# Attention row maxima written with their sign turned, and q scaled at its copy out of PSUM

## Chip, cores and metric

One core of a Trainium2 chip runs the whole program. The metric is the device time of one execution in microseconds (us), as the median of several runs. Times inside the program come from one profiled execution.

## What is computed

Four layers on x of shape [2, 1024, 128], all in fp32, each adding to x: a Mamba block (selective scan with 256 channels and 16 states), a feed-forward block, an attention block, and the feed-forward block again. The change touches the attention alone:

```
q = x @ W_query;  k = x @ W_key;  v = x @ W_value        # x is normalised first, 128 columns each
scores = einsum('bie,bje->bij', q, k) / sqrt(128)
attn   = softmax(scores, axis=1)                          # over i, the query's index
out    = einsum('bij,bie->bje', attn, v)
```

The softmax runs over the query's index i. The kernel therefore keeps a key tile of 128 keys j on the partitions and all 1024 queries i in the free dimension, so that a row of a tile is one softmax.

## The kernel before

The program is written by hand, engine by engine, with semaphores for every hand-over. PE is TensorE, DVE is VectorE, ACT is ScalarE, POOL is GpSimd.

**Order of the work.** The Mamba scan takes 32 states (16 states in each of 2 channel halves) per chunk of 512 tokens, and there are two chunks per batch. Per state and half, ACT writes a decay (L663), DVE multiplies an input row (`drive`, L948) and scans 512 tokens (`scan`, L965), POOL multiplies by the output row (L505), and PE sums the products (`y_sum`, L1313). PE also spreads the input rows over the partitions (`b_row`, L1307), for which DVE's L948 waits. The scan of batch 0 comes first, then the feed-forward block of batch 0, then the scan of batch 1 with the attention of batch 0 laid beside it, then a long feed-forward stretch, the attention of batch 1 by itself, and a last feed-forward stretch.

**Attention of batch 0, beside the scan of batch 1.** The scan's loop has 32 turns m. The table `KEY = (4, 7, 10, 14, 17, 21, 24, 27)` says at which turn each of the 8 key tiles J starts: PE's scores at turn KEY[J] (`scores`, L1410), DVE's `row_max` one turn later, ACT's `probabilities` (L717) two turns later, together with PE's transposes of them (`turn_probs`, L1421), then ACT's copies (L724, L727) and DVE's reciprocal of the sums (`invert_sum`, L1069), and PE's product with v (`p_v`, L1430) and DVE's addition to x (`add_attention`, L1075) with the next tile. On DVE all of it stands in one queue with the scan: after the two scans of a turn comes `row_max`, and the `drive` of the next turn behind it. After turn 17 DVE also gates the first chunk's result (`gate`, L984), and PE's next `y_sum` waits for that.

**Attention of batch 1.** PE, ACT and DVE run through the 8 key tiles with two sets of buffers. A turn of PE's queue is the transposes of tile J (L1421), the scores of tile J+2 (L1410) and the product with v of tile J (L1430). DVE takes the maxima of tile J+2 while PE is at that product, ACT the exponentials of J+2. DVE also makes half of the copies of the transposes (L1206).

**The pieces that the change touches.** `row_max` reduces 128x1024 scores in PSUM to one maximum per row (`mx`, L1061), waits for it on the same engine, and multiplies it by -1/sqrt(128) into `negm` (L1063):

```
dve.wait_ge(scores_ready, J + 1)
v_.tensor_reduce(mx[:, par:par + 1], flat(ps[:, bank:bank + 2, :]), AX_X, ALU.max).then_inc(mx_ready, 1)
dve.wait_ge(mx_ready, J + 1)
v_.tensor_scalar(negm[:, par:par + 1], mx[:, par:par + 1], -QK, None, ALU.mult).then_inc(negm_ready, 1)
```

`probabilities` waits for `negm_ready` and computes exp(QK * score + negm) over 128x1024, with the row sums as a second output. `qkv_copies` has ACT copy q, k and v of half a batch out of PSUM by `copy_out` (L585, 128x512 each), q and k into the tile `du`; this is done four times.

Of the kernel before, what the change touches and what calls it, by code (L numbers as in the profile page):

```python
# [13 lines left out]
ALU = mybir.AluOpType  # L14
ACT = mybir.ActivationFunctionType
AX_X = mybir.AxisListType.X
# [3 lines left out]
P = 128  # L20
# [13 lines left out]
QK = float(1.0 / np.sqrt(D))  # L34
# [73 lines left out]
HT = TILES // 2  # L108
# [50 lines left out]
def build(nc, hidden, norm_w, w_in, conv_w, w_x, w_dt, b_dt, a_log, d_param, w_out,  # L159
          w_q, w_k, w_v, w1, b1, phases, q_real, q_imag, w2, b2, out):  # L160
    with ExitStack() as ctx:
        def sb(name, shape, dt=F32):
            return ctx.enter_context(nc.sbuf_tensor(name, shape, dt))

        def sem(name):
            return ctx.enter_context(nc.semaphore(name))
# [63 lines left out]
        state = sb("state", [P, STEPS])  # L230
        y2 = sb("y2", [P, EH, CH])
        rsum = sb("rsum", [P, 2])
        mx = sb("mx", [P, 2])
        negm = sb("negm", [P, 2])
        rinv = sb("rinv", [P, 2])

# [12 lines left out]
        vt = ebuf[:, :].rearrange("p (i d) -> p i d", d=D)  # L249

        def qT(b):
            return du[:, b, 0, :]

        def kT(b):
            return du[:, b, 1, :]

        bc_dram = nc.dram_tensor("bc_scratch", [BATCH, 2 * NST, SEQ], F32, kind="Internal").ap()
        ps = ctx.enter_context(nc.psum_tensor("ps", [P, 8, CH], F32))
# [23 lines left out]
        side_copied = sem("side_copied")  # L282
# [34 lines left out]
        out_read = sem("out_read")  # L317
        scores_ready = sem("scores_ready")
        mx_ready = sem("mx_ready")
        negm_ready = sem("negm_ready")  # L320
        probs_ready = sem("probs_ready")
        rinv_ready = sem("rinv_ready")
        pT_in_psum = sem("pT_in_psum")
# [35 lines left out]
        def flat(ap):  # L359
            return ap.rearrange("p a t -> p (a t)")  # L360

        def cols(k):

            return slice(k % NCH * CH, (k % NCH + 1) * CH)
# [196 lines left out]
        def _(act):  # L561
            chain = Chain(act, act_chain)
            s = nc.scalar
# [7 lines left out]
            def silu_sin_tables():  # L571
                s.preload_act_table_set("silu_and_others")

            def copy_out(use, dsts, bias=None, func=None, uses=1):

                for t, dst in enumerate(dsts):
                    w = FIRST[use] + t
                    act.wait_ge(side_filled, w + 1)
                    src = ps[:, BANK[w], :]
                    if func is not None and bias is None:  # L580
                        s.activation(dst, src, func).then_inc(side_copied, 1)
                    elif func is not None:
                        s.activation(dst, src, func, bias=bias).then_inc(side_copied, 1)
                    else:
                        s.copy(dst, src).then_inc(side_copied, uses)  # L585
# [121 lines left out]
                        silu_sin_tables()  # L707

            def qkv_copies(b, h):
                copy_out(("qkv", (b, h)), [qT(b)[:, cols(h)], kT(b)[:, cols(h)], flat(vt[:, h * HT:(h + 1) * HT, :])])  # L710

            def probabilities(J, par, bank, reuse):
                act.wait_ge(negm_ready, J + 1)
                if reuse:
                    act.wait_ge(pT_in_psum, (J - reuse) * 2 + 2)
                    act.wait_ge(rinv_ready, J - reuse + 1)
                s.activation(pm[:, par, :], flat(ps[:, bank:bank + 2, :]), ACT.Exp, bias=negm[:, par:par + 1],  # L717
                             scale=QK, accum_out=rsum[:, par:par + 1]).then_inc(probs_ready, 1)

            def pT_copy(J, par, low, high, reuse):  # L720
                act.wait_ge(pT_in_psum, J * 2 + 1)
# [40 lines left out]
            for m in range(2 * NST):  # L762
# [13 lines left out]
                J = key_tile_at(m, 2)  # L776
                if J is not None:
                    probabilities(J, 0, SIDE, 1 if J else 0)
                J = key_tile_at(m, 3)
# [24 lines left out]
            for i in range(0, TILES // 2 - 1):  # L804
                for par in range(2):
                    J = i * 2 + (TILES + par)
# [14 lines left out]
        def _(dve):  # L821
            chain = Chain(dve, dve_chain)
            v_ = nc.vector
# [234 lines left out]

            def row_max(J, par, bank):
                dve.wait_ge(scores_ready, J + 1)  # L1060
                v_.tensor_reduce(mx[:, par:par + 1], flat(ps[:, bank:bank + 2, :]), AX_X, ALU.max).then_inc(mx_ready, 1)  # L1061
                dve.wait_ge(mx_ready, J + 1)
                v_.tensor_scalar(negm[:, par:par + 1], mx[:, par:par + 1], -QK, None, ALU.mult).then_inc(negm_ready, 1)  # L1063

            def invert_sum(J, par, reuse):
                dve.wait_ge(probs_ready, J + 1)
# [92 lines left out]
            for m in range(2 * NST):  # L1159
# [12 lines left out]
                J = key_tile_at(m, 1)  # L1172
# [410 lines left out]
```

## Time and profile before

| | |
|---|---|
| median of 3 runs | 467.49 us (466.95 to 469.21) |
| the profiled execution, its own time | 466.86 us |
| its span, first to last instruction | 465.1 us |
| DVE busy | 378.2 us, 81% of the span |
| PE busy | 377.9 us, 81% |
| ACT busy | 254.6 us, 55% |
| POOL busy | 258.5 us, 56% |
| mean granted TensorE clock | 0.928 of full speed |
| row maxima (L1061) | 16 instructions |
| scale and sign of the maxima (L1063) | 16 instructions |

The time outside the span is 1.8 us. A busy share is an average over stages: an instruction is worth its time only in a stage where its engine is the one that is waited for. Busy PE counts matmuls at either clock level.

### The profile page before, as it was taken

Reading aid. Unit: us, or ns where it says so; the run is one execution under the profiler, and the core shown is the slowest. Engines: PE = TensorE matmul, PEld = TensorE weight load, DVE = VectorE, ACT = ScalarE, POOL = GpSimd, SP = SyncE. Lnnn points to the kernel's source line nnn. Section 1 sums busy time; section 2 is a strip of 40 time slices with the busy share of each in tenths; the row PEclk is TensorE's granted clock in tenths of the full one; section 3 lists DMA queues with packets and bytes.
Section 4 is the critical chain, followed back from the end, with each engine's and each line's share of the span. In section 5 each row is a group of like instructions: output and inputs, shape, how many; then the busy total and the mean of one; then the engine's idle time right before and its main releaser. Section 6 shows DMA issues by size and latency. Waiting matters only on the chain. (4 is left out here: it accounts for less than half of the span.)

```text
span 465.1 us, 4869 instructions
## 1 busy us (share of the span) xinstructions
PE 377.9 (81%) x1392; PEld 217.3 (47%) x1392; DVE 378.2 (81%) x645; ACT 254.6 (55%) x443; POOL 258.5 (56%) x259
## 2 busy tenths in 40 slices
PE   1959979978884995778799959998978877799794
PEld 0414434433431444554355425653646564577663
DVE  5989989997896998698999996999965983456465
ACT  2265678544556476554656643554565773434472
POOL 4818857765594992158777863778653505000530
PEclk9979979998899898779999988998999999999987
DMA  6235413460041233001212240000000000000001
GB/s 188 66 105 165 144 49 138 136 177 5 0 134 52 91 99 90 1 0 47 90 45 92 86 95 1 1 1 0 2 0 0 24 0 23 1 1 1 0 1 46
DMA packets 18027, 25.54 MB, mean 55 GB/s; under 512 B 2192, under 2 KB 7120, under 8 KB 18000
## 3 DMA queue, kind: packets, MB, share of 16 engines
q1 hardware_dynamic: 18000, 25.23, 17.9%
q8 instruction: 11, 0.18, 0.2%
q14 instruction: 16, 0.13, 0.1%
HBM read 23.92 MB, written 1.31 MB: 54 GB/s over the span
## 5 line engine op out<-in xcount | busy, mean ns | idle before, releaser
L505 POOL TENSOR_TENSOR prod<-hs,c_all 128x512 f32<-128x512 f32 x128 | 163.2, 1298 | 81.5 <-DVE hs L965 61.2
L1313 PE MATMUL ps<-prod,ident 128*128 128x512 f32 x256 | 131.6, 637 | 7.3 <-DVE y L984 6.2
L663 ACT ACTIVATE ps<-delta,a_sb 128x512 f32<-128x512 f32 x128 | 87.9, 691 | 73.7 <-DVE hs L965 73.1
L965 DVE TENSOR_TENSOR_SCAN hs<-ps,state,dbu 128x512 f32<-128x512 f32 x64 | 78.2, 1264 | 8.2 <-issue 7.7
L965 DVE TENSOR_TENSOR_SCAN hs<-ps,dbu 128x512 f32<-128x512 f32 x64 | 74.3, 1205 | 6.1 <-ACT ps L663 2.8
L1313 PEld LDWEIGHTS ps<-prod,ident 128*128 128x128 f32 x256 | 51.0, 202 | 57.8 <-issue 40.5
L948 DVE TENSOR_TENSOR dbu<-ps,du 128x512 f32<-128x512 f32 x112 | 72.0, 678 | 4.0 <-PE ps L1307 3.1
L456 POOL TENSOR_TENSOR rstd<-var_eps,minus_half 128x4 f32<-128x4 f32 (+1 forms) x15 | 16.8, 1121 | 98.2 <-DVE var_eps L830 93.7
L1307 PE MATMUL ps<-b,bsel 96*128 96x512 bf16 x64 | 26.1, 408 | 34.6 <-DVE dbu L948 32.6
L1377 PE MATMUL ps<-w_sb,u 128*128 128x128 f32 x256 | 40.5, 308 | 14.1 <-DVE u L1028 14.0
L1377 PEld LDWEIGHTS ps<-w_sb,u 128*128 128x128 f32 x256 | 36.9, 217 | 25.4 <-DVE u L1028 21.5
L1363 PE MATMUL ps<-xnT,w_sb 128*128 128x512 f32 x64 | 37.2, 680 | 7.2 <-ACT xnT L585 4.2
L1022 DVE SCALAR_TENSOR_TENSOR u<-delta,coef,ps 128x512 f32<-128x512 f32 x32 | 23.8, 745 | 14.4 <-ACT delta L694 14.0
L1430 PEld LDWEIGHTS ps<-ebuf,delta 128*128 128x128 f32 x256 | 30.9, 192 | 8.6 <-issue 8.6
L1061 DVE TENSOR_REDUCE mx<-ps 128x1 f32<-128x1024 f32 x16 | 19.4, 1212 | 17.7 <-PE ps L1410 17.7
L1272 PE MATMUL ps<-xnT,wconv 128*128 128x512 f32 x64 | 33.0, 649 | 0.7 <-ACT xnT L585 0.7
L1430 PE MATMUL ps<-ebuf,delta 128*128 128x128 f32 x256 | 31.3, 275 | 2.0 <-issue 2.0
L1410 PE MATMUL ps<-du 128*128 128x512 f32 x64 | 32.4, 630 | 0.7 <-ACT du L585 0.7
L1307 PEld LDWEIGHTS ps<-b,bsel 96*128 96x128 bf16 x64 | 6.3, 99 | 56.1 <-DVE dbu L948 49.6
L717 ACT ACTIVATE zs<-ps,negm 128x1024 f32<-128x1024 f32 x16 | 17.8, 1117 | 24.7 <-DVE negm L1063 24.7
L1014 DVE SCALAR_TENSOR_TENSOR s2buf<-s2buf,sbuf_ 128x512 f32<-128x512 f32 x32 | 24.4, 761 | 8.0 <-ACT s2buf L690 8.0
L694 ACT ACTIVATE delta<-s2buf 128x512 f32<-128x512 f32 x32 | 20.1, 629 | 17.4 <-DVE s2buf L1014 17.4
(123 smaller groups left out, 515.0 us busy)
## 6 DMA issues: line engine op xcount, KB each, us to landing
c_all<-bc_scratch SPq DMA_DIRECT2D x32, 512.0 KB, 3.7
b_rows<-bc_scratch SPq DMA_DIRECT2D x4, 1024.0 KB, 8.4
out_dram<-x_tok SPq DMA_DIRECT2D x4, 256.0 KB, 2.3
x_tok<-ttn_a_hidden_states_dram SPq DMA_DIRECT2D x2, 256.0 KB, 3.3
hs<-in_L_attn_a_conv_w_dram SPq DMA_DIRECT2D x1, 512.0 KB, 5.1
x_tok<-ttn_a_hidden_states_dram SPq DMA_DIRECT2D x1, 512.0 KB, 4.2
w_sb<-in_L_ffn_W_dram SPq DMA_DIRECT2D x2, 256.0 KB, 3.8
win_sb<-in_L_attn_a_W_in_dram SPq DMA_DIRECT2D x1, 256.0 KB, 4.2
```

What stands on the lines that cost most here:

```text
L505: g.tensor_tensor(prod[:, sl, :], hs[:, sl, :], c_row, ALU.mult).then_inc(prod_ready, 1)
L663: s.activation(ps[:, DA + h, :], delta[:, b, h, c * CH:(c + 1) * CH], ACT.Exp, scale=a_sb[:, h, bass.ds(i * NPT + r, 1)]).then_inc(dA_read ...
L948: v_.tensor_tensor(dbu[:, (2 * r + h) % SLOTS, :], ps[:, BB, :], du[:, b, h, c * CH:(c + 1) * CH], ALU.mult)\
L965: v_.tensor_tensor_scan(hs[:, sl, :], ps[:, DA + h, :], dbu[:, sl, :], initial, ALU.mult, ALU.add)\
L1014: v_.scalar_tensor_tensor(part[:, sl, :], whole[:, sl, :], ROUND, turn[:, sl, :], ALU.subtract, ALU.subtract)\
L1272: ins = mm(ps[:, bank, :], wconv_v[:, tap, h, :], xnT[:, b, tap + c * CH:tap + (c + 1) * CH], start=(tap == 0), stop=(tap == KCONV - 1))
L1307: mm(ps[:, BB, :], flat(bsel[:, bass.ds(i * NPT + r, 1), :]), b3[:, b, c * CH:(c + 1) * CH], start=True, stop=True).then_inc(B_ready, 1)
L1313: mm(ps[:, YY + h, :], ident[:, :], prod[:, (2 * r + h) % SLOTS, :], start=is0(i) and r == 0, stop=True, skip_group_check=True).then_inc(y ...
L1363: mm(ps[:, UP[(U - first) % 3], :], w1_v[:, U % FC, :], xT_of(b)[:, cols(h)], start=True, stop=True).then_inc(hid_in_psum, 1)
L1377: ins = mm(ps[:, SUM[g_ % 2], i * D:(i + 1) * D], act_sb[:, U % SLOTS, i * P:(i + 1) * P], w2_sb[:, f, :], start=(f == 0 and i == 0), stop ...
L1410: ins = mm(ps[:, bank + t, :], kt, qT(b)[:, t * CH:(t + 1) * CH], start=True, stop=True)
L1430: ins = mm(ps[:, bank, 0:D], pT[:, par, i, :], vt[:, i, :], start=(i == 0), stop=(i == TILES - 1))
```

## The change

`row_max` becomes one instruction: the reduction writes its result with the sign turned, straight into `negm`. The tile `mx` and the semaphore `negm_ready` are gone, and so is DVE's wait on its own result. The factor 1/sqrt(128) no longer stands in the exponential. It is applied to q instead, at the four copies of q out of PSUM: these become an ACTIVATE with the function Identity, an immediate scale and no bias, where they were a COPY. The exponential's scale falls back to 1. On ACT the number and the order of the instructions stay, on DVE 16 instructions are gone and the rest keeps its order; PE, POOL and SP are unchanged.

```diff
-            def copy_out(use, dsts, bias=None, func=None, uses=1):
+            def copy_out(use, dsts, bias=None, func=None, uses=1, scales=(None,)):
...
-                    if func is not None and bias is None:
+                    if scales[t] is not None:
+                        s.activation(dst, src, ACT.Identity, scale=scales[t]).then_inc(side_copied, uses)
+                    elif func is not None and bias is None:
...
-                copy_out(("qkv", (b, h)), [qT(b)[:, cols(h)], kT(b)[:, cols(h)], flat(vt[:, h * HT:(h + 1) * HT, :])])
+                copy_out(("qkv", (b, h)), [qT(b)[:, cols(h)], kT(b)[:, cols(h)], flat(vt[:, h * HT:(h + 1) * HT, :])], scales=(QK, None, None))
...
-                act.wait_ge(negm_ready, J + 1)
+                act.wait_ge(mx_ready, J + 1)
...
                 s.activation(pm[:, par, :], flat(ps[:, bank:bank + 2, :]), ACT.Exp, bias=negm[:, par:par + 1],
-                             scale=QK, accum_out=rsum[:, par:par + 1]).then_inc(probs_ready, 1)
+                             accum_out=rsum[:, par:par + 1]).then_inc(probs_ready, 1)
...
                 dve.wait_ge(scores_ready, J + 1)
-                v_.tensor_reduce(mx[:, par:par + 1], flat(ps[:, bank:bank + 2, :]), AX_X, ALU.max).then_inc(mx_ready, 1)
-                dve.wait_ge(mx_ready, J + 1)
-                v_.tensor_scalar(negm[:, par:par + 1], mx[:, par:par + 1], -QK, None, ALU.mult).then_inc(negm_ready, 1)
+                v_.tensor_reduce(negm[:, par:par + 1], flat(ps[:, bank:bank + 2, :]), AX_X, ALU.max, negate=True).then_inc(mx_ready, 1)
```

## Rows read from the trace of the kernel before

**Rows 1.** Windows: start:end us, length, busy us (x instructions), PEclk, DMA share, GB/s.

```profile
core 0: us, PE busy (x) PEld busy (x) DVE busy (x) ACT busy (x) POOL busy (x), PEclk, DMA share, GB/s
226.00:334.20 108.20, 96.90 (x375) 54.38 (x374) 102.87 (x148) 55.77 (x106) 77.69 (x66) 0.94 0.14 39
334.20:388.00 53.80, 42.27 (x203) 31.00 (x201) 40.40 (x89) 34.41 (x56) 24.43 (x36) 0.97 0.04 11
388.00:434.00 46.00, 40.40 (x238) 29.58 (x239) 21.09 (x55) 20.47 (x34) 6.49 (x15) 1.00 0.00 1
```

**Rows 2.** Groups by line: xcount, busy us, mean ns, idle before and its releaser.

```profile
L1061 DVE TENSOR_REDUCE mx<-ps 128x1 f32<-128x1024 f32 x16 | 19.4, 1212 | 17.7 <-PE ps L1410 17.7
L717 ACT ACTIVATE zs<-ps,negm 128x1024 f32<-128x1024 f32 x16 | 17.8, 1117 | 24.7 <-DVE negm L1063 24.7
L1063 DVE TENSOR_SCALAR negm<-mx 128x1 f32<-128x1 f32 x16 | 2.5, 153 | 0.6
```

**Rows 3.** Timeline of DVE, 236 to 242 us (start us, us, what, idle before).

```profile
236.69 2.33 DVE L965 TENSOR_TENSOR_SCAN hs<-ps,dbu 128x512 f32<-128x512 f32 x2
238.93 1.21 DVE L1061 TENSOR_REDUCE mx<-ps 128x1 f32<-128x1024 f32 x1
240.18 0.15 DVE L1063 TENSOR_SCALAR negm<-mx 128x1 f32<-128x1 f32 x1
240.26 1.29 DVE L948 TENSOR_TENSOR dbu<-ps,du 128x512 f32<-128x512 f32 x2
```

**Rows 4.** Waits of DVE, 216 to 334.3 us: total us, times, longest.

```profile
DVE mx L1061 <- PE ps L1410: 3.8, 1, 3.8
```

**Rows 5.** Timeline, 265 to 268 us: the fourth key tile.

```profile
265.18 1.29 DVE L948 TENSOR_TENSOR dbu<-ps,du 128x512 f32<-128x512 f32 x2
...
266.73 0.38 PE L1307 MATMUL ps<-b,bsel 96*128 96x512 bf16 x1
267.15 1.29 DVE L948 TENSOR_TENSOR dbu<-ps,du 128x512 f32<-128x512 f32 x2 [0.68 <-PE ps L1307]
```

**Rows 6.** Timeline, 275 to 283 us: PE behind the gate, the fifth key tile.

```profile
275.84 3.78 PE L1313 MATMUL ps<-prod,ident 128*128 128x512 f32 x4 [3.15 <-DVE y L984]
...
279.42 3.16 PE L1410 MATMUL ps<-du 128*128 128x512 f32 x4
...
282.61 1.23 DVE L1061 TENSOR_REDUCE mx<-ps 128x1 f32<-128x1024 f32 x1 [3.80 <-PE ps L1410]
282.63 1.88 PE L1313 MATMUL ps<-prod,ident 128*128 128x512 f32 x4
```

**Rows 7.** The windows view over that stretch, columns as in Rows 1.

```profile
275.80:282.40 6.60, 6.56 (x8) 2.63 (x9) 3.01 (x4) 1.38 (x2) 3.96 (x4) 0.53 0.00 0
```

**Rows 8.** The chain that ended last: start us, us, what.

```profile
333.02 1.19 DVE hs L965
...
427.81 0.16 DVE negm L1063
```

**Rows 9.** Timeline of PE, 396 to 407 us: attention of batch 1.

```profile
396.13 1.98 PE L1410 MATMUL ps<-du 128*128 128x512 f32 x4 [0.68 <-ACT du L585]
...
401.85 1.06 PE L1421 MATMUL ps<-ident,zs 128*128 128x128 f32 x8 [1.99 <-ACT zs L717]
...
406.25 1.04 PE L1421 MATMUL ps<-ident,zs 128*128 128x128 f32 x8
```

**Rows 10.** Timeline of ACT, 407 us: the end of an exponential.

```profile
407.13 0.19 ACT L717 ACTIVATION_READ_ACCUMULATOR zs<-ps,negm 128x1 f32 x1
```

**Rows 11.** Timeline, 430 to 431 us: the last but one key tile.

```profile
430.13 0.69 DVE L1206 COPY delta<-ps 128x512 f32<-128x512 f32 x1
...
430.93 2.02 PE L1430 MATMUL ps<-ebuf,delta 128*128 128x128 f32 x16 [1.75 <-issue]
```

**Rows 12.** Groups by line, 128x512 out of PSUM on ACT, columns as in Rows 2.

```profile
L685 ACT ACTIVATE sbuf_<-ps,b_turns 128x512 f32<-128x512 f32 x32 | 21.7, 679 | 9.0 <-PE ps L1363 8.9
...
L585 ACT COPY du<-ps 128x512 f32<-128x512 f32 x8 | 4.5, 584 | 4.3 <-PE ps L1399 4.3
...
L581 ACT ACTIVATE u<-ps 128x512 f32<-128x512 f32 x2 | 1.2, 598 | 6.0 <-PE ps L1272 6.0
```

More of the change, by code:

```diff
@@ L232, in build @@
         rsum = sb("rsum", [P, 2])
-        mx = sb("mx", [P, 2])
         negm = sb("negm", [P, 2])
@@ L319, in build @@
         mx_ready = sem("mx_ready")
-        negm_ready = sem("negm_ready")
         probs_ready = sem("probs_ready")
```

## Prediction

> **What bounds the kernel now.** I read the windows first, to see which engine is full in the two stages that hold an attention, then the groups of the lines that the change touches, then the timelines around them, and last the chain of waits.
>
> The attention of batch 0 lies beside the scan of batch 1, from 226 to 334.2 us. There DVE is busy 102.87 of 108.20 us, PE 96.90, POOL 77.69 and ACT 55.77 [rows 1]. DVE is the bound, and the waits say how tightly: its one large wait is 3.8 us, for the scores of the fifth key tile [rows 4]. An instruction taken from DVE's queue there moves what is behind it forward.
>
> The attention of batch 1 lies between 388 and 434 us. There DVE is busy 21.09 of 46.00 us and PE 40.40, at the full clock of 2.4 GHz [rows 1]. In the loop over its key tiles the transposes of PE start at 401.85 and again at 406.25 [rows 9], so that a turn takes 4.40 us. The second of them starts without an idle time ahead of it. PE is the bound, and what DVE saves there must show on PE to count.
>
> The chain of waits holds the last scans of DVE at 333.02 us [rows 8]. The feed-forward stretch, the attention of batch 1 and the end are downstream of them, so a gain that reaches the end of the scan is still there at the end of the program.
>
> **What the change removes, in batch 0.** L1063 takes 153 ns [rows 2], but the place it takes in DVE's queue is what counts. At the second key tile the reduction starts at 238.93 and runs 1.21 us; L1063 starts at 240.18, behind its wait for the reduction, and the next instruction, L948, at 240.26 [rows 3]. From the reduction's start to that of L948 it is 1.33 us. Without L1063 and the wait, how long is it? No row shows a reduction followed by anything else. The nearest is the pair ahead of it in the same queue: the scans start at 236.69 and run 2.33 us, to 239.02, and the reduction starts at 238.93, 0.09 us ahead of their recorded end [rows 3]. If L948 follows the reduction in this way, it starts 1.21 - 0.09 = 1.12 us behind the reduction's start, and a tile saves 1.33 - 1.12 = 0.21 us. The other bound is that L948 can't start before the point at which L1063 starts now, because something in the reduction itself holds the next one back: then a tile saves 240.26 - 240.18 = 0.08 us. I take 0.2, by the row that it is nearest to, since L948 waits for nothing of the reduction, as the reduction waits for nothing of the scan.
>
> This is where the notes on the chip speak against the change's second half, the wait that is gone. The Trainium skill, in VectorE: DVE Perf Modes, The DRAIN you can't avoid, says of eight copies with and without a semaphore behind each that "the semaphore costs nothing extra here". By that rule only the 0.08 us would be saved per tile, and the sum below would be 0.6 us in place of 1.4. The rows above speak for more: 0.09 us of overlap where there is no wait, and 0.04 us of gap (238.93 + 1.21 = 240.14 to 240.18) where there is one.
>
> Which of the eight tiles count? At the fourth, DVE goes on at 265.18 and then stands for 0.68 us until PE's L1307 of 266.73 has spread the next input row [rows 5]. PE had its own queue before it, so a gain of 0.2 us at this tile only lengthens that wait. It counts for nothing. At the fifth, DVE stands 3.80 us until 282.61 for the scores. That could swallow what the first tiles gave, but it does not: the scores stand on PE behind the sums that start at 275.84, and these had waited 3.15 us for DVE's gate L984 [rows 6]. DVE starts that row of waits itself, so it moves with DVE. The other seven tiles count: 7 x 0.2 = 1.4 us.
>
> **What it removes, in batch 1.** Nothing, I think. The exponential of a tile ends at 407.13 + 0.19 = 407.32 us [rows 10], while the next transposes start at 406.25 for the tile before it [rows 9]. Those that need it come one turn of 4.40 us later, at 410.65, so it has 3.3 us to spare. The chain of waits does go through L1063 at 427.81, with 0.16 us [rows 8]. But the product with v that comes next starts at 430.93, right behind DVE's copy L1206, which ends at 430.13 + 0.69 = 430.82 [rows 11]. That copy waits for the transposes and stands in DVE's queue behind work that waits for PE, so an earlier exponential opens a wait there. 0 us, with 0.2 as the upper bound.
>
> **What it adds.** The four copies of q become ACTIVATEs. A copy from PSUM takes 584 ns; an ACTIVATE without a bias takes 598 ns (L581), one with a bias from a tile 679 ns (L685) [rows 12]. The new one has no bias, so it takes 598: 0.014 us more, and 0.095 at most. One of the four is on the path: PE's scores at 396.13 stood 0.68 us for it [rows 9]. The other three have k's copy, v's matmuls or scan work behind or beside them. If that cover went, they would add 0.04 us together. 0.01 us, upper bound 0.4. The exponential costs the same with a scale of 1. The reduction with its sign turned has no row: I take it at its 1212 ns [rows 2], since the sign concerns the result of each row alone. Its bounds are that and one small instruction more inside it, 0.15 us, which is the cost of L1063.
>
> **Sum.** 466.86 - 1.4 + 0.01 = 465.5 us against the profiled execution's own time. The median of the three runs is 0.63 us above that execution, so the predicted median is 467.49 - 1.4 = 466.1 us. Under about 0.5% (2.3 us) a measurement of this kernel can't well be told from no change, so this counts as within it.
>
> **The rivals.**
> 1. The wait costs nothing and a tile saves 0.08 us: 7 x 0.08 = 0.6, time 466.9. For it: no row shows a reduction with a free follower. Against: the overlap in [rows 3].
> 2. All 16 tiles pay. ACT stood 24.7 us for L1063 over its exponentials [rows 2], which looks like a delay that any gain shortens. Then 16 x 0.2 = 3.2 us, time 464.3. Against: PE is full in batch 1, and its exponentials are early.
> 3. The clock. From 275.80 to 282.40 the granted clock is 0.53, about the level of 1.2 GHz, after PE had been idle for 3.15 us [rows 6, 7]. Four matmuls took 3.78 us and four more 3.16, where four of this form take 1.88 at 2.4 GHz: 3.78 + 3.16 - 2 x 1.88 = 3.2 us that DVE stood for. Everything before it moves by some 0.6 us. If the clock doesn't fall, or comes back half way, the kernel gains another 3.2 or 1.6 us: times 462.9 or 464.5. For it: the idle time is a matter of a few tenths. Against: the gate that makes PE idle is still there.
> 4. The other side, slower. The same thing happens at a place where it does not now: PE idles 1.99 us ahead of 401.85 [rows 9], and keeps the full clock behind it [rows 1]. If the new timing lets the clock fall there, the loop of batch 1, where PE is the bound, runs at half speed. A stretch like the 6.6 us of [rows 7] costs 3.3 us of PE's work; net 467.49 - 1.4 + 3.3 = 469.4. From 2.8 us of low clock on (half of it lost, 1.4) the kernel is slower than before, and from 7.4 us on by more than 0.5%.
> 5. The change doesn't do what it says: the turned sign costs inside the reduction what L1063 cost outside, and 467.5 stays; or it takes a second pass over the row, which adds 1.2 us to each of the seven tiles, net 467.5 - 1.4 + 8.4 = 474.5.
>
> **How the numbers follow.** Forecast 0.47 (465.8 to 466.4, by 0.21 us on eight tiles and 0.15 on seven); rival 1 0.15; rival 2 0.05; rival 3 0.15; rival 4 0.10, of which 0.04 over 0.5%; rival 5 0.08, of which 0.02 for the second pass. Faster by over 0.5% are rivals 2 and 3: 0.20. Slower by over 0.5%: 0.04 + 0.02 = 0.06. The rest, 0.74, is within. The range from 464.0 to 468.5 takes in the forecast, rivals 1 and 2, the half gain of the clock, the tie, and the small part of rival 4; it leaves out the full gain of the clock, the larger part of rival 4 and the second pass.
>
> **What would show it.** Right: a reduction of still about 1.21 us with L948 behind it at 1.12 us from its start; a copy of q of 0.60 us; the fifth tile's reduction some 0.6 us earlier against the start of the scan, with its wait for the scores still there; the last scans 1.4 us earlier; in batch 1 the turn of 4.40 us unchanged, and ACT waiting there for the reduction as before. Wrong: L948 at 1.25 us from the reduction's start (rival 1), turns in batch 1 shorter than 4.40 (rival 2), a granted clock that differs from [rows 7] in the stretch at 275 or from 1.00 in batch 1 (rivals 3 and 4), or a reduction of 1.36 us or 2.4 us (rival 5).

## The result and the profile after

The changed kernel took 463.45 us (median of 6 runs, 461.71 to 464.35), the kernel before 467.88 us (median of 6, 466.62 to 469.21). The ratio is 0.990, with a 95% interval of 0.987 to 0.993: faster by 4.4 us. The forecast was 466.1 us and no change that can be told; the range from 464.0 on missed the time by 0.55 us. A later set of 12 runs put the gain lower, at 2.8 us (below), which is still more than the 1.4 us of the sum. Ratios with an interval leave out runs more than 1.5% above the fastest of their kernel, which below are nine of the twelve of doubled and eight of the twelve of delay_after.

The profiled execution took 462.77 us, with a span of 460.9 us, 4.2 us under the one before. In its timeline of DVE, at the second key tile, the step looks like this (start us, us, what):

```profile
234.92 2.33 DVE L965 TENSOR_TENSOR_SCAN hs<-ps,dbu 128x512 f32<-128x512 f32 x2
237.17 1.20 DVE L1061 TENSOR_REDUCE negm<-ps 128x1 f32<-128x1024 f32 x1
238.28 1.28 DVE L948 TENSOR_TENSOR dbu<-ps,du 128x512 f32<-128x512 f32 x2
```

From the reduction's start to that of L948 it is 1.11 us, where it was 1.33 [rows 3]. The reduction takes no more time with its sign turned, and L948 starts 0.09 us ahead of its recorded end. The same timeline further on shows what came of it:

```profile
262.77 1.28 DVE L948 TENSOR_TENSOR dbu<-ps,du 128x512 f32<-128x512 f32 x2
264.98 1.29 DVE L948 TENSOR_TENSOR dbu<-ps,du 128x512 f32<-128x512 f32 x2 [0.94 <-PE ps L1305]
...
279.11 1.22 DVE L1061 TENSOR_REDUCE negm<-ps 128x1 f32<-128x1024 f32 x1 [2.47 <-PE ps L1408]
...
329.58 2.44 DVE L965 TENSOR_TENSOR_SCAN hs<-ps,state,dbu 128x512 f32<-128x512 f32 x2
```

Behind the fourth tile the wait for the input row has grown from 0.68 [rows 5] to 0.94 us: what that tile saved is waited off. The wait of the fifth tile is 2.47 us in place of 3.80 [rows 6], and that is no doing of DVE: q_only below has 2.47 us too, without the saving. The groups by line (xcount, busy us, mean ns, idle before) show the durations that the sum used:

```profile
L1061 DVE TENSOR_REDUCE negm<-ps 128x1 f32<-128x1024 f32 x16 | 19.3, 1212 | 18.0 <-PE ps L1408 18.0
...
L579 ACT ACTIVATE du<-ps 128x512 f32<-128x512 f32 x4 | 2.4, 592 | 2.1 <-PE ps L1397 2.1
L585 ACT COPY du<-ps 128x512 f32<-128x512 f32 x4 | 2.3, 579 | 4.0 <-PE ps L1397 4.0
```

1212 ns with the sign as without it [rows 2], and 13 ns between q's ACTIVATE and k's COPY. In the attention of batch 1, the timelines of PE and of ACT:

```profile
398.81 1.06 PE L1419 MATMUL ps<-ident,zs 128*128 128x128 f32 x8 [1.98 <-ACT zs L717]
...
403.21 1.04 PE L1419 MATMUL ps<-ident,zs 128*128 128x128 f32 x8
...
407.59 1.04 PE L1419 MATMUL ps<-ident,zs 128*128 128x128 f32 x8
```

```profile
407.26 1.11 ACT L717 ACTIVATE zs<-ps,negm 128x1024 f32<-128x1024 f32 x1 [2.70 <-DVE negm L1061]
```

The turns are 4.40 and 4.38 us, as before [rows 9]. Last, the windows (columns as in Rows 1) behind the gate, at the start of the feed-forward stretch, and at the projections of batch 1:

```profile
273.60:280.20 6.60, 6.53 (x12) 2.88 (x13) 4.13 (x6) 1.38 (x2) 3.94 (x4) 0.74 0.00 0
...
340.00:346.10 6.10, 3.91 (x28) 3.29 (x28) 5.46 (x13) 3.64 (x7) 0.00 (x0) 1.00 0.00 0
...
383.60:387.40 3.80, 3.74 (x5) 1.68 (x6) 0.72 (x6) 1.89 (x3) 2.60 (x6) 0.50 0.01 2
```

The first was at 0.53 before [rows 7], though PE had been idle for the same 3.15 us ahead of it in both profiles; the sums and the scores behind it took 2.77 and 2.83 us here, where they took 3.78 and 3.16 [rows 6]. Part of the difference is clock. The first tile's reduction came at 226.30 us here and at 227.60 before: 1.3 us of the 4.2 were there before DVE saved anything. Of what the change touches, only two of q's copies lie ahead of that point. Comparing two single profiles can't separate these.

### The profile page after: what moved, and what is told of

Its sections match the earlier page's. It is cut to its first block, busy times and chain, and to the rows that moved or that the text cites. A ratio compares the mean times of both kernels' runs of the same rounds, so it can differ in the third digit from the quotient of the medians.

```text
span 460.9 us, 4853 instructions
## 1 busy us (share of the span) xinstructions
PE 370.9 (80%) x1392; PEld 212.5 (46%) x1392; DVE 376.2 (82%) x629; ACT 254.6 (55%) x443; POOL 258.0 (56%) x259
## 4 chain that ended last, share of the span: by engine, by line
DVE 38%; PE 33%; ACT 13%; issue 11%; POOL 2%; DMA 1%; DVEq 0%; SPq 0%; ACTq 0%; POOLq 0%
DVE hs L965 17%; PE ps L1311 8%; DVE dbu L948 6%; ACT ps L663 6%; PE ps L1270 4%; PE ps L1408 4%; PE ps L1428 4%; DVE u L1022 3%; PE ps L1361 3%; DVE s2buf L1014 3%; ACT delta L694 2%; DVE stats L845 2%; PE ps L1375 2%; PE ps L1419 2%; POOL prod L503 1%
## 5 line engine op out<-in xcount | busy, mean ns | idle before, releaser
L1311 PE MATMUL ps<-prod,ident 128*128 128x512 f32 x256 | 126.4, 614 | 7.9 <-DVE y L984 6.2
L948 DVE TENSOR_TENSOR dbu<-ps,du 128x512 f32<-128x512 f32 x112 | 71.9, 677 | 4.4 <-PE ps L1305 3.8
L1311 PEld LDWEIGHTS ps<-prod,ident 128*128 128x128 f32 x256 | 48.6, 194 | 56.8 <-issue 35.7
L1375 PE MATMUL ps<-w_sb,u 128*128 128x128 f32 x256 | 39.0, 300 | 15.0 <-DVE u L1028 14.7
L1375 PEld LDWEIGHTS ps<-w_sb,u 128*128 128x128 f32 x256 | 35.6, 210 | 26.8 <-DVE u L1028 22.4
L1061 DVE TENSOR_REDUCE negm<-ps 128x1 f32<-128x1024 f32 x16 | 19.3, 1212 | 18.0 <-PE ps L1408 18.0
L1270 PE MATMUL ps<-xnT,wconv 128*128 128x512 f32 x64 | 31.8, 629 | 0.7 <-ACT xnT L585 0.7
```

The costliest lines, as they stand in the source:

```text
L948: v_.tensor_tensor(dbu[:, (2 * r + h) % SLOTS, :], ps[:, BB, :], du[:, b, h, c * CH:(c + 1) * CH], ALU.mult)\
L1270: ins = mm(ps[:, bank, :], wconv_v[:, tap, h, :], xnT[:, b, tap + c * CH:tap + (c + 1) * CH], start=(tap == 0), stop=(tap == KCONV - 1))
L1311: mm(ps[:, YY + h, :], ident[:, :], prod[:, (2 * r + h) % SLOTS, :], start=is0(i) and r == 0, stop=True, skip_group_check=True).then_inc(y ...
L1375: ins = mm(ps[:, SUM[g_ % 2], i * D:(i + 1) * D], act_sb[:, U % SLOTS, i * P:(i + 1) * P], w2_sb[:, f, :], start=(f == 0 and i == 0), stop ...
```

## The experiments

The times of one kernel are spread, for before from 463.9 to 470.4 us, and go in part with the mean granted clock of the run. So I compare means over all runs of a kernel, each with the mean of the kernel before from the same set of measurements. A mean of 12 runs has a standard error of 0.3 to 0.7 us (the spread of its runs over the root of 12), of 1.0 to 1.2 for doubled and delay_after, and one of 6 runs 0.6 to 0.9; two means can be told apart from about twice that on.

| kernel | runs | mean us | before, same set | difference | mean clock |
|---|---|---|---|---|---|
| before_again | 12 | 468.1 | 467.2 | +0.9 | 0.935 |
| q_only | 12 | 467.6 | 467.2 | +0.4 | 0.936 |
| max_only | 12 | 464.7 | 467.2 | -2.4 | 0.940 |
| after_again | 12 | 464.4 | 467.2 | -2.8 | 0.942 |
| wait_kept | 12 | 465.9 | 466.4 | -0.5 | 0.936 |
| batch0_new | 12 | 463.8 | 466.4 | -2.6 | 0.941 |
| batch1_new | 12 | 466.3 | 466.4 | -0.1 | 0.937 |
| warm_after | 12 | 463.0 | 466.4 | -3.4 | 0.942 |
| doubled | 12 | 472.6 | 466.7 | +5.8 | 0.919 |
| warm_before | 12 | 465.9 | 466.7 | -0.8 | 0.936 |
| delay_after | 12 | 467.4 | 466.7 | +0.7 | 0.931 |
| warm_more | 6 | 461.9 | 466.7 | -4.8 | 0.945 |
| warm_more_before | 7 | 463.8 | 467.9 | -4.1 | 0.947 |
| warm_more_again | 6 | 462.3 | 467.9 | -5.6 | 0.947 |
| warm_more_doubled | 12 | 465.7 | 467.9 | -2.1 | 0.945 |
| warm_end | 6 | 460.6 | 467.9 | -7.3 | 0.956 |

The kernel before, in these four sets, had mean clocks of 0.936, 0.936, 0.935 and 0.933.

One execution of each was profiled. Three points cut it into four stretches: the start of the first key tile's reduction, that of DVE's last scans, and that of PE's projection to q of batch 1. The table has the first in us from the span's start and the other stretches by their length.

| profile | first reduction at | to the last scans | to the projection | to the end | span |
|---|---|---|---|---|---|
| before | 227.60 | 106.57 | 54.34 | 76.59 | 465.1 |
| before_again | 229.75 | 106.60 | 54.13 | 76.22 | 466.7 |
| batch1_new | 228.30 | 106.61 | 54.39 | 75.70 | 465.0 |
| q_only | 226.30 | 105.01 | 55.62 | 77.27 | 464.2 |
| changed kernel | 226.30 | 103.28 | 54.08 | 77.24 | 460.9 |
| after_again | 226.18 | 103.27 | 54.73 | 76.32 | 460.5 |
| batch0_new | 225.55 | 103.27 | 54.73 | 76.35 | 459.9 |
| delay_after | 225.83 | 105.00 | 53.41 | 75.66 | 459.9 |
| warm_more_before | 229.32 | 103.52 | 53.81 | 76.65 | 463.3 |
| warm_more | 227.59 | 101.58 | 54.55 | 77.38 | 461.1 |

**The two kernels once more.** No edit.

> The kernel before once more, against itself, to see how far two sets of runs of one program stand apart and how its profile varies. Both theories expect a ratio of 1.000 within 0.003. What is read in the profile: the start of the first key tile's reduction (227.60 us in the first profile), the wait of the fifth (3.80 us) and the granted clock of both attention stages. If these move by 1 us or more from one profile of the same program to the next, the differences of that size between the profiles of before and after are not the change's doing.

> The changed kernel once more. If the 2.7 us above the seven tiles' 1.7 us are an accident of single profiles and of few runs, the ratio falls back to about 0.996 (1.7 us of 468). If they are brought about by the change in every run, it stays at 0.990 plus or minus 0.002.

before_again: ratio 1.002 (0.999 to 1.005), and its profile has the first reduction at 229.75 us, 2.15 later than the other profile of the same program. So 1.3 us ahead of the attention can come and go without the change. Whether they do so evenly is another matter: in the ten profiles of kernels with one instruction a tile in batch 0 the first reduction starts at 225.6 to 227.7 us, 226.4 on the mean, in the eight with two or three at 225.2 to 229.8, 228.1 on the mean. Why is not shown. after_again: ratio 0.995 (0.992 to 0.998), mean 2.8 us below before. The expectation left out this middle: the gain falls from the first measurement's 4.4 us, but not to 1.7. Eight of its runs lie between 462.1 and 463.9 us, with clocks of 0.943 to 0.953, and four at 467.3 to 467.5 us, with 0.928 to 0.936. The first six runs of the changed kernel had none of the latter.

**The change's two halves.** q_only takes the change and puts the two instructions back:

```diff
-                v_.tensor_reduce(negm[:, par:par + 1], flat(ps[:, bank:bank + 2, :]), AX_X, ALU.max, negate=True).then_inc(mx_ready, 1)
+                v_.tensor_reduce(mx[:, par:par + 1], flat(ps[:, bank:bank + 2, :]), AX_X, ALU.max).then_inc(mx_ready, 1)
+                dve.wait_ge(mx_ready, J + 1)
+                v_.tensor_scalar(negm[:, par:par + 1], mx[:, par:par + 1], -1.0, None, ALU.mult).then_inc(negm_ready, 1)
```

> q is scaled at its copy and the exponential's scale is 1 as in the changed kernel, but the maxima still take two instructions with the wait between them (the second multiplies by -1). Theory A (the whole gain comes from the vector engine's queue in batch 0, and from what it shifts): within 0.3% of before, ratio 0.997 to 1.003, DVE's L948 at 1.33 us behind the start of the reduction. Rival B (the gain comes from the exponential without a scale or from the new q copies): ratio 0.99, as the whole change.

max_only takes the change and copies q as before, so that the factor 1/sqrt(128) is left out altogether:

```diff
-                copy_out(("qkv", (b, h)), [qT(b)[:, cols(h)], kT(b)[:, cols(h)], flat(vt[:, h * HT:(h + 1) * HT, :])], scales=(QK, None, None))
+                copy_out(("qkv", (b, h)), [qT(b)[:, cols(h)], kT(b)[:, cols(h)], flat(vt[:, h * HT:(h + 1) * HT, :])], scales=(None, None, None))
```

> The single reduction with its sign turned, as in the changed kernel, but q is copied unscaled and the exponential's scale is 1: the factor 1/sqrt(128) on the scores is left out, so softmax is taken of unscaled scores. Theory A: ratio of the whole change, 0.990 plus or minus 0.003, L948 at 1.11 us behind the start of the reduction. Rival B: ratio 1.00.

q_only: ratio 1.001 (0.999 to 1.004). max_only: 0.996 (0.993 to 0.999), mean 2.4 us below before. The gain is the reduction's, not that of the copies or the exponential. By luck the profile of q_only starts the attention at the same point as that of the changed kernel, 226.30 us, and has the same 2.47 us of wait at the fifth tile, so the two can be laid side by side. Its timeline of DVE:

```profile
226.30 1.20 DVE L1063 TENSOR_REDUCE mx<-ps 128x1 f32<-128x1024 f32 x1
...
237.40 1.20 DVE L1063 TENSOR_REDUCE mx<-ps 128x1 f32<-128x1024 f32 x1
238.63 0.15 DVE L1065 TENSOR_SCALAR negm<-mx 128x1 f32<-128x1 f32 x1
238.72 1.29 DVE L950 TENSOR_TENSOR dbu<-ps,du 128x512 f32<-128x512 f32 x2
...
331.31 2.44 DVE L967 TENSOR_TENSOR_SCAN hs<-ps,state,dbu 128x512 f32<-128x512 f32 x2
```

The last scans start at 331.31 here and at 329.58 in the changed kernel, from the same start: the direct saving is 1.73 us. Against the profile of before, q_only's stretch up to the last scans is shorter by 1.56 us (106.57 and 105.01) with the same instructions on DVE; 1.33 of it is the fifth tile's wait. The spans, 464.2 and 460.9, are 3.3 us apart, so 1.6 more came later, and the timeline of PE in q_only shows where:

```profile
342.09 1.26 PE L1379 MATMUL ps<-w_sb,u 128*128 128x128 f32 x8 [2.06 <-DVE u L1030]
344.14 4.13 PE L1379 MATMUL ps<-w_sb,u 128*128 128x128 f32 x16 [0.79 <-DVE u L1030]
```

The changed kernel runs 8 of these in 1.16 us, and the next 8 likewise, with waits between them:

```profile
342.39 1.16 PE L1375 MATMUL ps<-w_sb,u 128*128 128x128 f32 x8 [0.89 <-DVE u L1028]
344.44 1.16 PE L1375 MATMUL ps<-w_sb,u 128*128 128x128 f32 x8 [0.89 <-DVE u L1028]
```

The granted clock is 1.00 there, and in q_only 0.57 from 342 to 349 us. This is no property of the changed kernel: in the profile of after_again, the same program, the clock of this stretch is 0.76.

**Which batch pays.** q_only with the single reduction for one batch alone; this is batch0_new, and in batch1_new the condition is J >= TILES (the semaphore's counts follow):

```diff
+                if J < TILES:
+                    v_.tensor_reduce(negm[:, par:par + 1], flat(ps[:, bank:bank + 2, :]), AX_X, ALU.max, negate=True).then_inc(negm_ready, 1)
+                    return
```

> The single reduction for the 8 key tiles of batch 0 only; those of batch 1 take two instructions and the wait. Theory A (all of it comes from DVE's queue beside the scan): ratio as the whole change, mean 464.3 plus or minus 1. Rival (all 16 tiles pay): half of the gain is lost, mean 466.

> The single reduction for the 8 key tiles of batch 1 only. Theory A: no gain, mean 467.5 plus or minus 0.8, a turn of 4.38 us in the loop of batch 1, exponentials 0.2 us earlier in it and nothing else. Rival (all 16 tiles pay): mean 466 and a turn of 4.2 us.

batch0_new: ratio 0.995 (0.991 to 0.998), mean 2.6 us below before, as much as the whole change within the noise. batch1_new: 1.000 (0.997 to 1.003). Its timeline of PE:

```profile
402.65 1.07 PE L1426 MATMUL ps<-ident,zs 128*128 128x128 f32 x8 [1.99 <-ACT zs L719]
...
407.05 1.04 PE L1426 MATMUL ps<-ident,zs 128*128 128x128 f32 x8
```

A turn of 4.40 us with the single reduction. The tiles of batch 1 don't pay; those of batch 0 do, less one.

**The instruction or the wait.**

```diff
                 v_.tensor_reduce(negm[:, par:par + 1], flat(ps[:, bank:bank + 2, :]), AX_X, ALU.max, negate=True).then_inc(mx_ready, 1)
+                dve.wait_ge(mx_ready, J + 1)
```

> The changed kernel, but DVE still waits for its own reduction before it goes on; only the small instruction is gone. It tells whether the wait or the instruction held the queue. My prediction's first choice: L948 starts 0.03 to 0.05 us behind the reduction's recorded end, 1.24 us from its start, so that the wait alone costs 0.13 us of the 0.22 a tile. Rival (the wait costs nothing): L948 at 1.11 us as in the changed kernel. Time: 0.9 us above the changed kernel's mean of 464.3, by either less than the runs can tell; it is read from the profile.

The timeline of DVE:

```profile
237.59 1.21 DVE L1061 TENSOR_REDUCE negm<-ps 128x1 f32<-128x1024 f32 x1
238.83 1.29 DVE L948 TENSOR_TENSOR dbu<-ps,du 128x512 f32<-128x512 f32 x2
...
330.54 2.44 DVE L965 TENSOR_TENSOR_SCAN hs<-ps,state,dbu 128x512 f32<-128x512 f32 x2
```

L948 stands 1.24 us behind the start of the reduction, as the first choice said. Its first reduction starts at 226.31, so its last scans come 104.23 us later; it is 103.28 in the changed kernel and 105.01 in q_only. That would make 0.95 us for the wait and 0.78 for the instruction, but the stretch also holds different clocks: from one reduction to the next the wait adds 0.12 to 0.18 us in six of the eight intervals, 0.41 in the first (the granted clock from 226 to 270 us is 0.96 here and 1.00 in the changed kernel) and -0.30 up to the fifth tile, whose wait for the scores is 2.18 us here. The step itself is cleaner: of its 0.21 us (1.32 in q_only, 1.24 here, 1.11 in the changed kernel) the wait is 0.13 and the instruction 0.08. The mean is 1.6 us above that of after_again and 2.2 above batch0_new of the same set, where I had expected 0.9; with standard errors of 0.7 this does not decide.

**The step doubled.** The kernel before with the sign and the factor in two steps for batch 0:

```diff
-                v_.tensor_scalar(negm[:, par:par + 1], mx[:, par:par + 1], -QK, None, ALU.mult).then_inc(negm_ready, 1)
+                if J < TILES:
+                    v_.tensor_scalar(mx[:, par:par + 1], mx[:, par:par + 1], -1.0, None, ALU.mult).then_inc(turned_ready, 1)
+                    dve.wait_ge(turned_ready, J + 1)
+                v_.tensor_scalar(negm[:, par:par + 1], mx[:, par:par + 1], QK if J < TILES else -QK, None, ALU.mult).then_inc(negm_ready, 1)
```

> The kernel before with one more small instruction and one more wait for each of the 8 key tiles of batch 0 (the sign and the factor in two steps). The direct cost of a step is known now (1.73 us at the end of the scan for 8 steps, less one that fell into a wait). Theory D (direct cost, plus a share for the clock that follows the timing in a regular way): 2.7 us slower than before, ratio 1.006. Rival E (the clock's share is a matter of where its low stretches happen to fall and has no fixed sign): the scan ends 1.9 us later at the same start, but the time rises by anything from 0.5 to 3.5 us.

Neither size is met. The profile (span 463.4) shows the last scans 106.06 us behind the first reduction, 1.05 us more than q_only. The mean rose by 5.8 us. Ten of the 12 runs lie between 471.7 and 475.7 us with a clock of 0.911 to 0.922, two at 465.2 and 466.3 with 0.946. Its ratio is 1.002 (0.996 to 1.008), which rests on three runs. None of the 29 runs of before in this set lies above 470.0 us or below a clock of 0.929, so the ten are hardly chance. But the profile is of one of the quick two, and no trace shows where the others lost their time. That a cost of 1.05 us on DVE changes how often the program runs at the low clock is what the counts say; how it does so is not shown.

**Holding the clock.** If PE's idle time ahead of a stretch sets its clock, filling the idle time must hold it. Three fp32 matmuls into a bank that is free, ahead of the wait for the gate, in the changed kernel and in the one before:

```diff
                 if state_n == 1 and q:
+                    if q == 2 * NCH - 1:
+                        pe.wait_ge(pT_high, 4)
+                        for _ in range(3):
+                            mm(ps[:, SIDE, :], ident[:, :], w1_sb[:, :], start=True, stop=True)
                     pe.wait_ge(y2_ready, EH * q)
```

> The changed kernel with three fp32 matmuls of 128x512 whose result is overwritten, put where PE waits for the gate at the 18th turn of the scan of batch 1, so that PE's idle time of about 3 us there is filled (they write a bank that is free until the next scores). Theory C (the granted clock carries what the direct saving does not explain): the clock in the 6.6 us behind the gate is 1.00, the fifth tile's wait falls from 2.47 us to 0.7 or less, and the mean time falls by 1.5 to 3.2 us below the changed kernel's, to 461 to 463. Rival (the clock there is harmless, as PE has room): the wait stays above 2 us and the time is within 0.5 us.

> The kernel before with the three filling matmuls ahead of the gate's wait. Theory C: the fifth tile's wait falls from 3.8 us (2.5 in some profiles) to 0.8, so the mean falls by 1.4 to 3 us below the kernel before. Together with warm_after, whose mean lies 3.4 us below before and 0.8 below the changed kernels of the same calls, it tells whether the clock's low stretch behind the gate is what the change shortened: if it is, the change saves only its direct 1.7 us on top of warm_before.

The timeline of warm_after, PE and then DVE:

```profile
270.87 2.84 PE L1338 MATMUL ps<-w_sb,ident 128*128 128x512 f32 x6
274.13 1.98 PE L1311 MATMUL ps<-prod,ident 128*128 128x512 f32 x4 [0.42 <-DVE y L984]
275.95 1.88 PE L1412 MATMUL ps<-du 128*128 128x512 f32 x4
```

```profile
277.87 1.23 DVE L1061 TENSOR_REDUCE negm<-ps 128x1 f32<-128x1024 f32 x1 [0.77 <-PE ps L1412]
```

The sums and the scores take 1.98 and 1.88 us in place of 2.77 and 2.83 in the changed kernel, and DVE waits 0.77 us in place of 2.47. The granted clock from 276 to 283 us is 1.00 in all seven profiles with this fill and 0.52 to 0.92 in the eleven without. The place is fixed, yet the mean gains only 0.6 us against after_again, 0.8 against batch0_new of the same set and 0.8 in the kernel before, each with an error as large, and not the 1.5 and more that the wait had lost. In the profile of warm_before PE runs at the low clock in the feed-forward stretch:

```profile
345.29 4.12 PE L1381 MATMUL ps<-w_sb,u 128*128 128x128 f32 x16 [0.89 <-DVE u L1028]
```

It did so already in the kernel before, where the chain that ended last has these matmuls:

```profile
346.97 3.78 PE ps L1377 x16
```

So the fill did not move the low clock here: both places run low in the profiles of before, before_again, batch1_new, q_only and wait_kept, which have no fill.

warm_more fills that place too, in the first three turns of the feed-forward stretch:

```diff
                     aside(n, 1)
+                    if groups[0] == 2 and n in (1, 2, 3):
+                        bank = side_bank(("half", 5), 0)
+                        for _ in range(2 if n == 1 else 1):
+                            mm(ps[:, bank, :], ident[:, :], w1_sb[:, :], start=True, stop=True)
```

> warm_after with four more filling matmuls in the first three turns of the feed-forward stretch behind the scan, where PE waits 2.0, 0.9 and 0.9 us for DVE's L1028. Theory C extended to this stretch: its matmuls no longer run at the low clock in any run, the mean falls below warm_after's 463.0 by 0.5 to 1.5 us. Rival: the fills cost PE as much as they win, since PE meets the low clock with more work; the mean stays at 463 or rises.

Mean 461.9 us, ratio 0.989 (0.984 to 0.994). From 342 to 360 us the granted clock is 1.00 in the five profiles with these fills, and below it in 12 of the 13 without. With the same seven fills in the kernel before and in the doubled one:

> The kernel before with all seven filling matmuls of warm_more (three ahead of the gate's wait, four in the first turns of the feed-forward stretch). With the clock held in both places, the changed kernel (warm_more, 461.9 over 6 runs) and this one should differ by the direct 1.7 us: theory H expects a mean of 463.6 plus or minus 0.8. Rival: the difference stays at the 2.7 us of the unfilled kernels or more (mean 464.6 and up), and the clock's share comes from other places.

> warm_more once more, since only 6 runs of it counted: mean 461.9 plus or minus 1 against 464.3 of the changed kernel. It is the partner of warm_more_before in the same call.

> The kernel with three small steps a key tile, whose mean rose by 5.8 us at a mean clock of 0.919, with the same seven filling matmuls. Theory H: its low clock came from the two filled places, so the mean falls to 465.5 plus or minus 1, which is 1.9 us above warm_more_before. Rival I: its low clock came from elsewhere (the first scan or batch 1 by itself), and the mean stays above 470.

warm_more_before 463.8 us, the two sets of warm_more together 462.1 us (12 runs): a difference of 1.7 us with a standard error of 0.7 (1.5, with 1.0, in the same set). That fits theory H, and it doesn't exclude the 2.7 us of its rival. The two profiles don't show the 1.7 as the direct saving either: between them lie 1.7 us ahead of the first reduction, 1.94 up to the last scans, and 1.5 the other way behind those, where warm_more has the low clock at the projections of batch 1. With the gate's place filled, the direct saving in the profiles is thus 1.94 us in place of 1.73; the 0.2 more lie between the first two tiles, where the kernel before has a stretch at the low clock (0.54 from 230.7 to 234.4 us in the profile of before). warm_more_doubled is at 465.7 us, 7 us below the unfilled one, and 2.0 us above warm_more_before, of which its profile's scan shows 1.1 (104.63 us from the first reduction to the last scans, 103.52 in warm_more_before). Rival I is out: the fills take the doubled kernel's long times away. That its low clock lay in these two places follows only if the fills do nothing else to the timing.

**A delay at the end of the scan.** The changed kernel with two idle reductions of DVE ahead of the last scans:

```diff
+                if m == 2 * NST - 1:
+                    for j in range(2):
+                        v_.tensor_reduce(mx[:, j:j + 1], u[:, 1, 0, 0:780], AX_X, ALU.max)
```

> The changed kernel with two idle reductions on DVE (128x780 each, 1.7 us together, result unused) ahead of the last two scans of batch 1, so that the feed-forward stretch starts as late as with two instructions a tile. Theory F (what the change gained beyond 1.7 us lies in the feed-forward stretch, where its first matmuls of L1375 now run ahead of the point at which the clock falls): all of the gain goes, the mean is 2.7 us above the changed kernel's, and in the profile those matmuls run at 0.26 us each again or DVE's wait for s2buf is 3.5 to 4.3 us in place of 2.9. Rival G (the extra gain lies inside the scan): the mean rises by the 1.7 us alone.

In PE's timeline of the profiled execution:

```profile
342.70 3.75 PE L1379 MATMUL ps<-w_sb,u 128*128 128x128 f32 x16 [0.92 <-DVE u L1029]
```

0.23 us each, near what F says, and DVE's wait for s2buf is 3.4 us. But batch0_new has that wait at 3.8 us with no delay, and after_again the same granted clock of 0.76 from 342 to 349 us, so these signs don't speak for F:

```profile
DVE s2buf L1016 <- ACT s2buf L692: 3.8, 1, 3.8
```

Nor did the delay reach the path. In DVE's timeline of the changed kernel, behind the last scans, and in that of delay_after:

```profile
333.73 0.69 DVE L1014 SCALAR_TENSOR_TENSOR s2buf<-s2buf,sbuf_ 128x512 f32<-128x512 f32 x1 [1.46 <-ACT s2buf L690]
336.25 0.75 DVE L1022 SCALAR_TENSOR_TENSOR u<-delta,coef,ps 128x512 f32<-128x512 f32 x1 [1.83 <-ACT delta L694]
337.41 1.29 DVE L984 TENSOR_TENSOR y<-ps,zs 128x512 f32<-128x512 f32 x2 [0.41 <-PE ps L1311]
```

```profile
333.44 0.68 DVE L1015 SCALAR_TENSOR_TENSOR s2buf<-s2buf,sbuf_ 128x512 f32<-128x512 f32 x1
335.86 0.75 DVE L1023 SCALAR_TENSOR_TENSOR u<-delta,coef,ps 128x512 f32<-128x512 f32 x1 [1.74 <-ACT delta L695]
337.19 1.29 DVE L985 TENSOR_TENSOR y<-ps,zs 128x512 f32<-128x512 f32 x2 [0.59 <-PE ps L1315]
```

The 1.46 us that DVE stood waiting take most of it: the gate (L984, here L985) comes 111.11 us behind the first reduction without the delay and 111.36 with it. The chain that ended last leaves DVE in the pair of scans ahead of the last, in front of the idle reductions. So this run doesn't test a delay of 1.7 us, and decides nothing between F and G. The mean is 0.7 us above before and 3.1 above after_again, with a standard error of 1.3; the ratio is 0.990 (0.986 to 0.995), from four runs. The runs fall apart into three between 460.5 and 461.7 us (clock 0.954), two between, and seven from 469.6 to 470.9 us (0.918 to 0.922). The three are faster than all 18 runs of the changed kernel, and their profile has the low clock in the feed-forward stretch and not at the projections of batch 1. None of those 18 runs is above 467.6 us: what moved is how often the long times come, and no trace shows why.

**A third place.** warm_more with a fill in each of the turns 14 to 16 of that stretch:

```diff
+                    if groups[0] == 2 and n in (14, 15, 16):
+                        mm(ps[:, side_bank(("half", 8), 0), :], ident[:, :], w1_sb[:, :], start=True, stop=True)
```

> warm_more with three more filling matmuls in the last turns of that feed-forward stretch, where PE waits 0.9, 1.6 and 0.8 us for L1028 ahead of the projections of batch 1, which ran at half clock in most profiles of the changed kernel (3.8 us for four matmuls in place of 2.0). Theory: they run at full clock, 1.8 us less on the path of PE; the mean is 0.5 to 1.8 us below warm_more's. Rival: the fills themselves run at the low clock and cost as much, mean unchanged or higher.

The projections of batch 1, in PE's timeline of the changed kernel and of warm_end:

```profile
383.66 2.08 PE L1397 MATMUL ps<-xnT,wq_sb 128*128 128x512 f32 x2 [0.68 <-ACT xnT L585]
385.53 1.91 PE L1397 MATMUL ps<-xnT,wk_sb 128*128 128x512 f32 x2
```

```profile
381.08 1.12 PE L1407 MATMUL ps<-xnT,wq_sb 128*128 128x512 f32 x2 [0.68 <-ACT xnT L585]
382.05 1.02 PE L1407 MATMUL ps<-xnT,wk_sb 128*128 128x512 f32 x2
```

The first of these lines takes 1.12 us in nine other profiles too, before and after_again among them, and 2.08 in eight; none of the nine fills this place, so one profile doesn't show that the fill did it, and the "most profiles of the changed kernel" of the expectation is one of two. Mean 460.6 us over 6 runs, ratio 0.986 (0.982 to 0.990) to before, and 1.5 us below the two sets of warm_more, with a standard error of 0.8. It beats both kernels: its slowest run, 462.2 us, is below the mean of the changed kernel.

## Why the prediction was wrong

**The place of the gain** was right. It lies in DVE's queue beside the scan of batch 1; batch 1's own tiles give nothing, at a turn of 4.38 to 4.40 us; the chain's 0.16 us at L1063 was indeed no gain. max_only, batch0_new and batch1_new show it.

**The price per tile** was right, 0.21 against 0.22 measured. The rule of the Trainium skill, in VectorE: DVE Perf Modes, The DRAIN you can't avoid, that a semaphore costs nothing extra would have given 0.08. It does not carry over to a small result that the engine waits for itself: wait_kept measures 0.13 us a tile for such a wait, and here the measurement decides.

**The sum over the tiles** was too small by 0.3 us: 1.4 against 1.73. The fourth tile's saving was lost, as said. But eight tiles at 0.22 are 1.76, and only the one loss of about 0.24 is to be taken off, so there is another 0.2 from elsewhere. It comes at the end of the scan, where DVE had stood still between 331.0 and 331.14 us before and does not now, which I had not priced. The scans at 333.02 us [rows 8], which the prediction calls the last, are the last pair but one; the last start at 334.17. The saving passes both, so the sum does not change, but delay_after was put behind the point that counts.

**The clock** is the step that failed. The prediction put it among the rivals, with 0.15 that it would help and 0.10 that it would harm, and in the sum gave it nothing: the forecast is the time of a clock that stays as it was, less 1.4. Of the 4.2 us between the two profiles' spans, DVE's saving is 1.73. In its place the table of stretches has 1.30 us ahead of the first reduction, for which the prediction had no term, and 1.56 us of clock up to the last scans, which is the half gain of rival 3 (0.74 in place of 0.53, the fifth tile's wait shorter by 1.33); behind them the changed kernel is 0.4 us longer. But q_only has the same 226.30 us and the same 2.47 us of wait without the saving, so for these two profiles that help was luck.

**What is left on the mean** is smaller. The four sets with one instruction a tile in batch 0 and nothing added (the first six runs, after_again, max_only, batch0_new) lie 4.6, 2.8, 2.4 and 2.6 us below before, each with a standard error of 0.6 to 0.8, so about 1 us is there beyond the direct 1.73. Over the 35 runs of before in the first set, 0.01 of mean granted clock goes with 2.2 us (1.4 to 2.9 in the other sets). The last three run at 0.940 to 0.942, before at 0.936: 0.005 x 220 = 1.1 us, an estimate. It makes up the difference, but a correlation doesn't show that the change brings it about, and the filled kernels, with 1.7 plus or minus 0.7 us, can't tell the direct saving from 2.7. Where the 1 us lies stays open too: the fills don't reach the 226 us ahead of the first reduction, in which the profiles differ by up to 4.5 us. doubled and delay_after say that the mean can go up by several us for a small change on DVE; the mechanism has no trace.

**The range** also rested on one profiled execution and three runs of before. Their spread, 2.3 us, was less than half of what 35 runs showed (464.8 to 470.1). The 4.4 us of the first measurement are thus 1.7 us direct, about 1 us that goes with the clock, and the rest a matter of how few runs there were: none of its six runs fell among the long times near 467.4 us that after_again has four times in twelve. The mean of after_again, 464.4 us, lies inside the range, its median, 463.2 us, does not.

## What to carry to other kernels

In a queue that bounds its stage, count an operation by the start of its neighbours, not by its own duration: a 153 ns instruction that waited for the engine's own result held the queue for 0.22 us, and more than half of it was the wait. Before a small gain is measured or forecast, see at which clock the stages run in several executions, ahead of the change as well as behind it: two profiles of the same program lay 2.15 us apart at the first reduction. The clock is then a term with a size of its own. Filling PE's idle time in two places with matmuls whose result is not used took 4.1 us off the kernel before and about 2.3 off the changed one, as much as the change itself; with one place filled it was 0.6 to 0.8 us, no more than the noise. And before a delay is put in as a test, see that what follows it does not wait for something else: 1.7 us of idle work on DVE came through as 0.25 us at the gate.

## What was not expected of the hardware

The times of a program of one core fall into clusters that differ by up to 10 us (delay_after, 460.5 us at a mean granted clock of 0.954 and 470.9 us at 0.922). A reduction with its sign turned takes the same 1212 ns as one without. Behind the same 3.15 us of idle time ahead of the gate the granted clock was 0.53 in one profile and 0.74 in another, and with the idle time filled it was 1.00 in all seven; at 401.85 us PE kept 1.00 behind 1.99 us of idle time [rows 9].
